# One decoder layer on Trainium2: the experts' opening moved inside the attention's drain, two output products moved behind ten units

**Trace summary.** One profiled execution on the slowest core, in us unless ns is written; L12 is line 12 of the kernel. 1 busy time (PEld: TensorE's weight loads), 2 busy tenths in 40 slices (PEclk: granted clock), 3 DMA queues, 4 the chain that ended last, 5 costly groups with the idle time before them and its releaser, 6 DMA issues.

```text
span 768.6 us, 15115 instructions
## 1 busy us (share of the span) xinstructions
PE 706.3 (92%) x4958; PEld 640.7 (83%) x4958; DVE 563.7 (73%) x1174; ACT 472.8 (62%) x1066; POOL 350.2 (46%) x514
## 2 busy tenths in 40 slices
PE   4998888887999999999999996998999999999965
PEld 3888676676889999898999985877999999999855
DVE  4964688887878888888888885684778777776536
ACT  4444755447777777777777775353577776776401
POOL 0002566688998787878787775062000000000341
PEclk9999999999999999999999999899999999999978
DMA  9002400010200000000420030066376676660121
GB/s 296 4 1 81 174 1 1 1 34 28 63 8 2 7 0 7 0 7 0 140 71 0 0 104 1 3 245 215 117 234 197 229 252 198 223 220 29 56 68 56
DMA packets 45939, 64.81 MB, mean 84 GB/s; under 512 B 4288, under 2 KB 34880, under 8 KB 45632
## 3 DMA queue, kind: packets, MB, share of 16 engines
q1 hardware_dynamic: 40080, 56.45, 22.2%
q0 software_dynamic: 1536, 4.20, 1.7%
q10 hardware_dynamic: 4272, 3.51, 1.6%
HBM read 53.14 MB, written 11.01 MB: 83 GB/s over the span
## 4 chain that ended last, share of the span: by engine, by line
PE 61%; POOL 7%; DVE 4%; issue 4%; ACT 3%; another core or an unknown queue 1%; POOLq 0%; DVEq 0%; ACTq 0%
PE two L67 9%; PE two L69 7%; PE two L68 7%; PE bg L67 7%; PE bg L69 7%; PE bg L68 7%; PE bd L69 3%; PE bd L68 3%; PE bd L67 3%; PE two L321 3%; POOL under_dt L595 1%; PE two L296 1%; POOL under_raw L581 1%; POOL under_raw L576 1%
## 5 line engine op out<-in xcount | busy, mean ns | idle before, releaser
L1856 POOL DMA_INDIRECT gu_raw<-rows_out,slot x16 | 15.5, 971 | 201.3 <-DMA rows_out<-y_sb 196.7
L2002 ACT ACTIVATE sg<-bg 128x256 f32<-128x256 f32 (+1 forms) x95 | 40.7, 429 | 99.9 <-PE bg L69 89.5
L414 ACT ACTIVATE under_dt<-two,nb,under_raw 128x256 f32<-128x256 f32 x128 | 70.6, 562 | 44.8 <-DVE nb L497 44.8
L67 PE MATMUL bg<-xb_hi,gu_hi 128*128 128x256 f32 x300 | 86.2, 287 | 2.7 <-DVE xb_lo L2111 2.7
L69 PE MATMUL bg<-xb_hi,gu_lo 128*128 128x256 f32 x300 | 84.8, 283 | 0.0
L68 PE MATMUL bg<-xb_lo,gu_hi 128*128 128x256 f32 x300 | 84.8, 283 | 0.0
L2088 DVE TENSOR_TENSOR hf<-sg,bg 128x256 f32<-128x256 f32 (+1 forms) x95 | 45.0, 473 | 51.3 <-ACT sg L2002 49.2
L67 PE MATMUL two<-under_h 128*128 128x256 f32 (+1 forms) x208 | 66.9, 322 | 2.8 <-PEq L118 1.5
L68 PE MATMUL bd<-dn_lo,eh_hi 128*128 128x256 f32 x220 | 62.6, 285 | 3.4 <-issue 3.3
L69 PE MATMUL bd<-dn_hi,eh_lo 128*128 128x256 f32 x220 | 62.8, 286 | 2.1 <-issue 2.1
L595 POOL TENSOR_SCALAR under_dt<-under_dt,rec 128x256 f32<-128x256 f32 x128 | 62.3, 505 | 3.8 <-DVE rec L543 3.8
(11 more groups left out here) (292 smaller groups left out, 2532.9 us busy)
## 6 DMA issues: line engine op xcount, KB each, us to landing
gu_raw<-in_gu SPq DMA_DIRECT2D x17, 1280.0 KB
dn_raw<-in_dn SPq DMA_DIRECT2D x17, 640.0 KB
rows_in<-under_dt SPq DMA_DIRECT2D x1, 3840.0 KB, 13.1
rows_out<-y_sb SPq DMA_DIRECT2D x30, 128.0 KB, 2.1
x_blk<-rows_in ACTq DMA_DIRECT2D x13, 256.0 KB, 2.7
under_raw<-in_wq SPq DMA_DIRECT2D x1, 2048.0 KB, 8.0
under_raw<-in_wkv SPq DMA_DIRECT2D x1, 2048.0 KB, 12.6
under_raw<-in_wo SPq DMA_DIRECT2D x4, 512.0 KB, 4.0
```

The lines of the kernel that those rows point to most:

```text
L67: pe.matmul(out, lh, rh, start=first, stop=False)
L414: act.activation(self.prob[:, g % 2, h, :], self.b_s[:, h // 2, (h % 2) * MW:(h % 2 + 1) * MW], ACT.Exp, bias=self.nb[:, h:h + 1], scale=s ...
L2002: act.activation(sg[:, u % 3, 0:width(u)], gate_of(u), ACT.Silu).then_inc(f_sg, 1)
```

**Old kernel.**

- median of 3 runs: 770.0 us
- profiled execution: 770.26 us, its span 768.6 us
- PE busy: 706.3 us (92%), 4958 products
- DVE / ACT / POOL busy: 563.7 (73%) / 472.8 (62%) / 350.2 us (46%)
- mean granted TensorE clock: 0.983
- attention's drain: about 462 to 483 us
- tokens turned, logits: 482.5 to 488.9 us
- units 0 to 9 and `down(0)`: 488.9 to 529.7 us
- blocks from unit 15 on: from 548.1 us

**Computes.**

```python
x = _layernorm(x + _L0_attn_ref(x, ...))       # state space layer and MLP
x = _layernorm(x + _L0_xattn_ref(x, ctx, ...)) # attention, 16 heads, 4 KV heads
x = _layernorm(x + _L0_ffn_ref(x, ...))        # experts
# in the experts, T = 1024 tokens, E = 8, TOPK = 2, I = 640:
logits = einsum('th,eh->te', xt, w_router);  scores = sigmoid(logits)
topk_w, topk_i = top_k(scores, 2);  topk_w = topk_w / sum(topk_w)
expert_out = einsum('tei,ehi->teh', silu(xt @ wg) * (xt @ wu), wd)
out = einsum('te,teh->th', comb, expert_out)         # two experts a token
out = out + sum over 2 shared experts of (silu(xt @ sg) * (xt @ su)) @ sd
```

**Change tried.** Five moves, with no product added or removed:

- Three of the four `turn_x` calls, with their ACT copies and two of their DVE splits, go into the drain of the attention, and so does the gate half of unit 0. The third call writes to the bank `bg1` in place of a bank that the attention still uses.
- The low parts of the first shared expert's gate and up weights are made by DVE (`dve_weights`) in place of POOL.
- The up half of unit 0 goes ahead of the logits, and silu of unit 0 ahead of the sigmoid's exponential on ACT.
- `ranks` moves into unit 2, between its halves; `owners` moves ahead of `rest_h(0)`, and the last split of tokens, `dve_x(3)`, from behind the first unit to behind `rest_h(1)`.
- `down(0)` and `down(1)` move behind all ten units of groups 0 and 1, `down(1)` in two parts, with the turn of the first block's rows between them.

```diff
@@ pe_tail
         self.pe_turn_p(pe, 2, N2, None)
+        self.ex.pe_turn_x(pe, self, 0)
+        self.ex.pe_turn_x(pe, self, 1)
         self.pe_out(pe, LAST, 1, N1)
         self.pe_values(pe, 2, N2)
         self.pe_turn_p(pe, 3, N3, None)
+        self.ex.pe_turn_x(pe, self, 2)
         self.pe_out(pe, LAST, 2, N2)
         self.pe_values(pe, 3, N3)
+        self.ex.pe_unit(pe, 0, 0, 0)
         self.pe_out(pe, LAST, 3, N3)
@@ dve_tails
         self.dve_tail2(dve, LAST - 1)
+        self.ex.dve_weights(dve, 0)
         self.dve_o(dve, N1)
         self.dve_rec(dve, N3)
         self.dve_p(dve, N2)
+        self.ex.dve_x(dve, 0)
+        self.ex.dve_x(dve, 1)
         self.dve_o(dve, N2)
         self.dve_p(dve, N3)
+        self.ex.dve_weights(dve, 1)
         self.dve_o(dve, N3)
         self.dve_tail(dve, LAST)
-        self.ex.dve_x(dve, 0)
         self.dve_tail2(dve, LAST)
@@ pool_tail
             self.pool_step(pool, LAST, g, False, True)
-            if g >= 2:
-                self.ex.pool_weights(pool, g - 2)
...
+        def dve_weights(dve, s):
+            dve.wait_ge(w_gh[0], s + 1)
+            dve.tensor_tensor(gu_lo[0][:, s, :, :], gu_raw[0][:, s, :, :], gu_hi[0][:, s, :, :].bitcast(F32),
+                              ALU.subtract).then_inc(w_gl[0], 1)
...
@@ experts, act_program
-            for q in range(4):
-                act.wait_ge(r_t, q + 1)
-                act.activation(x_f[:, :, q * 256:(q + 1) * 256], turned[q][:, :].rearrange("p (k t) -> p k t", k=KT),
-                               ACT.Copy).then_inc(r_f, 1)
+            act.wait_ge(at.a_x2, BATCH)
+            act.wait_ge(s_zero, 16)
+            gate(0)
+            act_x(act, 3)
             act.wait_ge(r_c, 1)
             act.activation(eneg[:, :, :], logit[:, :, :], ACT.Exp, scale=-1.0).then_inc(r_e, 1)
...
@@ experts, pe_program
             for q in range(NG_):
-                gate_up(q, 0)
+                if q:
+                    gate_up(q, 0)
                 gate_up(q, 1)
-                if q:
+                if q >= 3:
                     down(q - 1)
-                else:
-                    ranks()
                 if 2 <= q <= NBLK:
                     turn_block(q - 1)
-                gate_up(q, 2)
+                if q == 0:
+                    pe_unit(pe, 0, 2, 0)
+                    ranks()
+                    pe_unit(pe, 0, 2, 1)
+                else:
+                    gate_up(q, 2)
                 gate_up(q, 3)
                 gate_up(q, 4)
                 if q == 1:
+
+                    down(0)
+                    down(1, 0)
                     turn_block(0)
+                    down(1, 1)
...
@@ experts, dve_program
                 if q == 1:
+                    rest_h(IT * q + 4)
+                    add(0, 0)
+                    add(0, 1)
+                    add(1, 0)
                     rest_x(0)
+                    add(1, 1)
```

More of the change, by code:

```diff
@@ new lines, in pe_logits, with pe_unit @@
+        def pe_logits(pe, b):
+            if b == 0:
+                pe.wait_ge(s_router, 32)
+            pe.wait_ge(r_f, b // 2 + 1)
+            for k in range(KT):
+                mm = pe.matmul(bd[0][:, b * E:(b + 1) * E], x_f[:, k, b * P:(b + 1) * P], wr[:, k, :],
+                               start=(k == 0), stop=(k == KT - 1))
+            if b == BATCH - 1:
+                mm.then_inc(r_l, 1)
+        def pe_unit(pe, q, i, s):
+            u, w = IT * q + i, weights_of(q)
+            c, ws = w % 2, slice(i * P, (i + 1) * P)
+            if i == 0 and s == 0:
+                if q < 2:
+                    pe.wait_ge(r_lo, 2 * q + 2)
+                elif not shared(q):
+                    pe.wait_ge(f_xlo, q - 1)
+            if s == 0 and before_on_bank(u) >= 0:
+                pe.wait_ge(f_h, before_on_bank(u) + 1)
+            if u == 0 and s == 1:
+                pe.wait_ge(r_f, 3)
+            if i == 0:
+                pe.wait_ge(w_gl[c], 2 * (w // 2) + s + 1)
+            for k in range(KT):
+                if shared(q):
+                    tok = slice((q % 2) * HALF, (q % 2 + 1) * HALF) if q < 2 else \
+                        slice((q - NBLK - 2) * HALF, (q - NBLK - 1) * HALF)
+                    x2 = (x_hi[:, k, tok], x_lo[:, k, tok])
+                else:
+                    x2 = (xT_hi[q % 2][:, k, :], xT_lo[q % 2][:, k, :])
+                mm = products(pe, (gate_of(u), up_of(u))[s], (gu_hi[c][:, s, k, ws], gu_lo[c][:, s, k, ws]), x2,
+                              k == 0, k == KT - 1)
+            if s == 1:
+                mm.then_inc(f_g, 1)
@@ L1867, in gate_up, with down @@
             def gate_up(q, i):
[L1868 to L1884, removed]
-                        else:
[L1886 to L1890, removed]
+                pe_unit(pe, q, i, 0)
+                pe_unit(pe, q, i, 1)
+            def down(q, part=None):
                 w = weights_of(q)
@@ L1909, in down @@
                 pe.wait_ge(f_hlo, IT * q + IT)
-                for t in range(4 if shared(q) else 2):
+                for t in range(4 if shared(q) else 2) if part is None else range(2 * part, 2 * part + 2):
                     ts = slice(t * P, (t + 1) * P)
@@ L2062, in act_program @@
                     round_gu(w, 0)
+                if q == 1:
+                    gate(IT * q + 2)
                 round_h(IT * q + 1)
@@ L2113, in rest_x, with add @@
                                   ALU.subtract).then_inc(f_xlo, 1)
-            def add(q):
-                for t in range(4):
+            def add(q, half):
+                for t in range(2 * half, 2 * half + 2):
                     b = (q % 2) * 4 + t
```

108 lines of the change are left out of this document (56 added, 52 removed).

**Estimate beforehand.** TensorE never idles from unit 15, so only earlier waits and slow products can be won. 1.70 + 2.75 + 3.05 - 1.6 + 2.6 = 8.5, less 2.0 and 0.2 for a clock fall: 6.3, median 763.7 us; range 759.5 to 768.5.

**After the run.** The edit saved 1.1% of the run time.

Four runs of the changed kernel took 762.99 to 764.49 us, median 763.6. The kernel before has, with a fourth run of 775.14, a median of 771.76. The ratio is 0.9888, 95% interval 0.9862 to 0.9914. The forecast was 763.7, within its range. But the likeliest case, on which that number stood, did not come: the clock stayed up, and in the trace other things were worse than summed. Between the medians the gain is 8.2 us (6.6 to 10.7 by the interval), where the forecast had 6.3 and the case of a clock that stays up 8.5.

What follows compares the result with a forecast made beforehand.

Steps and rivals of the forecast that it cites:

- the likeliest case: Opening behind the drain: the clock falls again and unit 1 becomes the slow one; 6.3 us gain, 763.7 us, chance 0.48.
- the case of a clock that stays up: Rival for the opening: full clock at logits and first units wins 3.05 us; gain 8.5, 761.5 us, chance 0.29.
- POOL's subtraction: Attention drain: moving it to DVE frees a tiny DVE instruction, making the chain to the output product 1.70 us earlier.
- The drain takes turns and half a unit: Turns and half of unit 0 fit into TensorE's drain waits of 1.42 and 1.41 us; 2.75 us leave the path.
- The routing becomes the path: Units 1 to 5: DVE's routing work outlasts TensorE's, giving 1.6 us of new waiting at units 4 and 5.
- The table loads: ACT loads its function tables twice more; the exponential's load ends about 0.2 us before it is needed, so nothing charged.
- The clock: Whether TensorE's clock falls around logits and first units: zero to 3.05 us won, the fall taken for likelier.
- Output products behind ten units: Middle, units 7 to 15: old waits and the loss inside down(0) go, 5.65, less a new wait; net 2.6 us.
- The new wait: At unit 15: group 2 loses its cover, so TensorE waits about 3.05 us where it waited 0.46.
- The loss inside `down(0)`: 2.49 us lost inside down(0), expected to go if the indirect stores were what held it.
- late signals of TensorE: Rival: beside the stores at units 5 to 9, four signals each 4.33 us late cost 11.7; 775.4 us, chance 0.08.
- From there every unit at the old distance: Sign of being right: after the wait at unit 15, every unit follows at its old distance.

Runs made afterwards that it cites:

- e1: Changed kernel with the low parts of the first shared expert's gate and up weights back on POOL; 770.66 us, ratio to before 0.994.
- b1: Kernel before with only the low parts of the gate and up weights moved from POOL to DVE; unit 5 came 4.92 us earlier.
- c0: The changed kernel itself, run and traced again without any edit; median 765.46 us, ratio to before 0.9887.
- e8: Changed kernel with group 3's gate and up weight splits moved beside the output products, dve_x(3) ahead of rest_h(1), owners behind it; 761.09 us, ratio to before 0.9838.
- e2: Changed kernel with down(0) and down(1) back at their old places, behind units 6 and 11; 768.92 us, ratio to before 0.9906.
- e2h: e2 with 8 of the 16 indirect stores, the rows of each token's second choice not written; 762.92 us in one run.
- e9: Changed kernel with SP's load of group 3's weights asked for behind the rows of the first two blocks; 767.14 us in one run.

**Why the prediction was right and wrong.**

*POOL's subtraction*: 1.70 reckoned, 1.69 in the changed kernel and 1.72 alone. Right, mechanism and size. What the reckoning did not see is that in the new order the subtractions on POOL would cost more than that: the wait can also bring the clock down (1.2 in e1), and the second one would hold up DVE's cast (1.4).

*The drain takes turns and half a unit*: right. Only 0.31 us of waiting are left in front of the turns.

*The routing becomes the path*: waits of 0.4 and 1.1 reckoned; about 0.3 at unit 4, 0.97 at unit 5. Right. The table loads cost nothing on the path, as taken.

*The clock* is the step that failed. "I take the fall for likelier" rested on 4.4 us of the same work left; there were 3.94 (483.34 to 487.28), and in ten traces of that order the clock did not fall. Up to unit 5, the case with the clock up gives 1.70 + 2.75 + 3.05 - 1.6 = 5.9, and 6.05 came. The forecast's own case gave 3.7. One caution: b1, in which TensorE waits 1.7 us less in the drain, keeps its clock over the same turns and logits, so part of the 3.05 may be the luck of the one trace of before. That one program can do either is shown elsewhere: behind the same wait of 2.86 us the clock fell in c0 and not in the first trace. The Trainium skill ("TensorE: Matmul & The Clock Gate", Part 1: The HAM clock gate) calls the window over which activity is watched free-running, so that the number of products at the lower clock after a start varies from run to run; the two traces show such a variation for a fall.

*Output products behind ten units*: 2.6 reckoned, 1.84 in the first trace, 3.31 in the second, less 1.5 that the clock took behind unit 15. The new wait was right (3.05, measured 2.86). The reason for the gain was only half right. The loss inside `down(0)` that should have gone came again in some traces (1.6 in the first) and not in others (c0, e8). What the move does remove was among the rivals: late signals of TensorE, which hit unit 9 at the old place (e2, 5.3 us with the clock, in one trace), and do not with half the stores (e2h). At the new place they still come, but nobody waits for them. That rival looked for them in the changed order, where they are harmless, and not in the old one.

*"From there every unit at the old distance"*: true for the first trace up to the last turn (141.6); the tail behind it was 1.0 longer, and c0 lost 1.5 to the clock.

So the total was right because errors cancelled. In the pair of traces: against the forecast's 6.3 the steps from the common wait to unit 15 gave 7.9, and 1.13 at the start and 1.0 in the tail, which were not in the sum, took most of that back. The first is chance: the one trace of before, against which I summed, had the shortest start of 14. Between the runs: the medians are 8.2 us apart (7.9 in c0's round, 773.36 - 765.46), near the 8.5 of the clock that stays up, and 763.7 was met because the 770.0 from which it was taken was a low draw of before. That too is luck.

The tail's 1.0 goes with the clock. In the stretch from 55 to 60 us behind the last turn the granted clock is 0.75 to 0.86 in the five traces whose tail takes 78.4 to 79.1, and 0.50 to 0.68 in the nine with 79.5 to 81.0. PE by stretch, before and then changed:

```profile
744.70:749.70 5.00, 5.00 (x19) 0.82 0.00 0
```

```profile
737.90:742.90 5.00, 5.00 (x16) 0.63 0.00 0
```

Why it comes back later in some stays open; the four kernels with `down(0)` and `down(1)` at their old places have 78.9 to 79.1 there, those with the new place 78.4 to 81.0.

**What to carry to other kernels.**

When a wait is taken from a matrix engine, reckon two prices, the wait and the clock that may fall behind it: here, between 466 and 560 us of the 14 traces, 9 of the 14 waits of 2.0 to 3.3 us were followed by a fall, which cost 1.2 to 2.7 more. A single trace is one draw of such falls, and so is the level that a forecast starts from: sum against marks inside the trace, not against its span alone, and set gains beside gains. And work that nobody waits for belongs beside the transfers that make signals late; at the other place the same lateness stood on the path.

**What was not expected of the hardware.**

Beside 16 indirect stores TensorE's signals reached ACT and DVE several us late, in the later half of the stores only. The longest was 5.0 us from the start of a unit's last product to ACT's silu (515.75 to 520.76 in e2); 0.5 is usual (508.62 to 509.11 in the changed kernel). With 8 stores this was not seen in either of two traces, and in e9 it was there with hardly a weight load beside it. That these waits are for TensorE follows from the program, since ACT's and DVE's other inputs were long there; the profile names no releaser, and as it models the ends of products, it does not show whether the products or their signals were late. What accumulates there was not settled.

A small DVE instruction was held until about the end of POOL's subtraction beside it: two columns of `nb` took 1.86 us in place of 0.16, and in e1 a 512-column cast took 3.16 in place of 0.41.
